# Moving nine value-projection halves and the weight reloads of the first attention stage of a fused layer kernel

## The diff under test

In `act_first`, ScalarE's absolute value of a weight piece stands ahead of the two attention evictions of the block, and the activation `act_q` stands between them. Of V of sequence 1, the second halves of nine blocks leave their place in the block loop: block 1 and block 3 are computed at the loop's end (positions "in" and "tail"), block 4 in the landmark step ("lm"), and 5, 7, 9, 10, 11 and 13 in the third stage of sequence 1, after the steps (pair, quarter) that `V_LATE` names. In the third stage VectorE evicts them, at the other positions ScalarE. Wk and Wq, which were loaded again by GpSimd's casting DMA from float32 for sequence 1, are stored as bf16 after the first cast and loaded again as bf16 by SyncE; the stores of WqT and Wo move into the third stage of sequence 0. The eight loads of plain weights in the prologue go out one block earlier. At the end of the third stage of sequence 1 the first half of the spilled w1 is loaded after four head pairs of `pe_a1`, the second after all eight. The diff, without the parts that only adapt counts:

```diff
@@ -46,19 +46,23 @@
 NPART = 4
 POLY = [(0, 1), (2,), (3, 4), (5,), (), (), ()]
 N_SP1 = 8
-PLAIN = {2: (4,), 5: (5,), 8: (6,), 9: (7,), 10: (8,), 11: (9,), 12: (10,), 13: (11,)}
+PLAIN = {1: (4,), 4: (5,), 7: (6,), 8: (7,), 9: (8,), 10: (9,), 11: (10,), 12: (11,)}
...
-BO0 = [(0,), (1,), (2, 3)]
+BO0 = [(0,), (1, 2), (3,)]
...
+V_LATE = [{},
+          {"in": (1, 0), "tail": (3, 5), "lm": (4, 2), (0, 3): (5, 5), (0, 4): (7, 7),
+           (1, 0): (9, 5), (1, 3): (10, 6), (2, 0): (11, 6), (4, 0): (13, 6)}]
+V_LATE_B = [[b for b, bank in late.values()] for late in V_LATE]
...
+
+
+def v_units():
+
+    out = []
+    for s in range(NSEQ):
+        for b in range(NB):
+            for h in range(2):
+                if h == 0 or b not in V_LATE_B[s]:
+                    n = len(out)
+                    out.append((s, b, h, 7 if s else n % 4))
+                if s and (b, h) == (NB - 2, 0):
+                    out.append((s, V_LATE[s]["in"][0], 1, V_LATE[s]["in"][1]))
+            if s and b == NB - 2:
+                out.append((s, V_LATE[s]["tail"][0], 1, V_LATE[s]["tail"][1]))
+        for pos, (b, bank) in V_LATE[s].items():
+            if pos not in ("in", "tail"):
+                out.append((s, b, 1, bank))
+    return out
+
+
+V_UNITS = v_units()
+V_INDEX = {u[:3]: n for n, u in enumerate(V_UNITS)}
+
+
+def v_late(s, pos):
+
+    if pos not in V_LATE[s]:
+        return 2 * NB * (s + 1)
+    return V_INDEX[s, V_LATE[s][pos][0], 1] + 1
+
+
+V_ALL = [v_late(s, (4, 0)) for s in range(NSEQ)]
+V_ACT = [2 * NB, v_late(1, "lm")]
+
+
+def v_last_on(bank, n):
+
+    return max([m + 1 for m in range(n) if V_UNITS[m][3] == bank], default=0)
 
 
 class Own:
@@ -171,7 +214,7 @@
         self.w1_sp = self.dram("w1_sp", [128, N_SP1 * 1024], BF16)
         self.w2_sp = self.dram("w2_sp", [128, NPC * 1024], BF16)
         self.wb_sp = {n: self.dram(n + "_sp", [128, KC * D], BF16)
-                      for n in ("WqT", "Wo")}
+                      for n in ("WqT", "Wo", "Wk", "Wq")}
 
     def on_chip(self):
         nc = self.nc
@@ -354,8 +397,13 @@
             self.sp_abs_load(sp, k)
         sp.wait_ge(S["ln_q"], NB)
         sp.dma_start(out=self.blk, in_=self.blk_d).then_inc(S["blk"], 16)
+        sp.wait_ge(S["wf_cv"], 4 * NPART)
+        sp.dma_start(out=self.wb_sp["Wk"], in_=self.slot[1]).then_inc(S["wb_st1"], 16)
+        sp.dma_start(out=self.wb_sp["Wq"], in_=self.slot[0]).then_inc(S["wb_st0"], 16)
         for k in range(N_ABS0 + 2, N_ABS3 + 2):
             self.sp_abs_load(sp, k)
+            if k == 15:
+                self.sp_copy_out(sp, "WqT", self.slot[1], "w_qt", "wb_st1")
             if k == 3:
                 self.sp_inv(sp, 0)
             if k == 9:
@@ -367,6 +415,7 @@
         sp.wait_ge(S["blk"], 16)
         sp.wait_ge(S["inv_st"], 16)
 
+        self.sp_copy_out(sp, "Wo", self.slot[0], "w_o", "wb_st0")
         sp.wait_ge(S["g_ps"], NPAIR)
         self.sp_ln(sp, 1, 2)
         for i in range(NB + 2):
@@ -375,10 +424,10 @@
             self.sp_ln(sp, 1, i + 3)
             if i + N_ABS3 + 2 < 2 * NPC:
                 self.sp_abs_load(sp, i + N_ABS3 + 2)
-            if i == 2:
-                self.sp_copy_out(sp, "WqT", self.slot[1], "w_qt", "wb_st1")
-            if i == 5:
-                self.sp_copy_out(sp, "Wo", self.slot[0], "w_o", "wb_st0")
+            if 0 <= i - 8 < NPART:
+                self.sp_copy_in(sp, "Wk", self.slot[1], "w_k", "wb_st1", i - 8)
+            if 0 <= i - 12 < NPART:
+                self.sp_copy_in(sp, "Wq", self.slot[0], "w_q", "wb_st0", i - 12)
         for k in (0, 1):
             self.sp_tern_load(sp, k)
         self.sp_at_wait(sp)
@@ -402,17 +451,16 @@
         sp.wait_ge(S["blk"], 32)
         for i in range(2):
             sp.wait_ge(S["xq_st%d" % i], 16 * NB)
+        for i in range(2):
+            sp.wait_ge(S["wt_st%d" % i], 16 * N_SP1 // 2)
+        sp.wait_ge(S["a1_ps"], 3 * NPAIR)
+        self.sp_w1(sp, 0)
         sp.wait_ge(S["o_ps"], NSEQ * NPAIR)
         self.sp_xq(sp, 0)
+        sp.wait_ge(S["a1_ps"], 4 * NPAIR)
+        self.sp_w1(sp, 1)
+        sp.wait_ge(S["zt_ps"], 2)
         self.sp_invbc(sp, 0)
-        sp.wait_ge(S["zt_ps"], 2)
-        sp.wait_ge(S["a1_ps"], 4 * NPAIR)
-        for i in range(2):
-            sp.wait_ge(S["wt_st%d" % i], 16 * N_SP1 // 2)
-        for i in range(2):
-            sp.dma_start(out=self.slot[1][:, i * 4096:(i + 1) * 4096],
-                         in_=self.w1_sp[:, i * 4096:(i + 1) * 4096]
-                         ).then_inc(S["w1_ld"], 16)
         for k in (NPC, NPC + 1):
             self.sp_tern_load(sp, k)
         for k in range(NPC - 1):
@@ -470,6 +518,11 @@
             sp.dma_start(out=self.xq_sp[s * NT + t][:, tb, :],
                          in_=self.xqst[g % 2]).then_inc(S["xq_st%d" % (g % 2)], 16)
 
+    def sp_w1(self, sp, i):
+        c = slice(i * 4096, (i + 1) * 4096)
+        sp.dma_start(out=self.slot[1][:, c], in_=self.w1_sp[:, c]
+                     ).then_inc(self.S["w1_ld"], 16)
+
     def sp_copy_out(self, sp, name, src, sem, done):
         S = self.S
         sp.wait_ge(S[sem], 16 * NPART)
@@ -479,8 +532,9 @@
 
         S = self.S
         if part == 0:
-            sp.wait_ge(S[done], 16)
-            sp.wait_ge(S["kl_ps"], 2)
+            sp.wait_ge(S[done], 32)
+            if name in ("WqT", "Wo"):
+                sp.wait_ge(S["kl_ps"], 2)
         c = slice(2 * part * D, (2 * part + 2) * D)
         sp.dma_start(out=dst[:, c], in_=self.wb_sp[name][:, c]
                      ).then_inc(S[sem], 16)
...
@@ -706,22 +760,17 @@
 
     def pe_v(self, pe, s, b, half):
         S = self.S
-        g = s * NB + b
-        n = 2 * g + half
+        n = V_INDEX[s, b, half]
+        bank = V_UNITS[n][3]
         if half == 0:
             pe.wait_ge(S["wv_cg"], 4)
             pe.wait_ge(S["wv_ca"], 1)
             pe.wait_ge(S["wv_cd"], 1)
-            pe.wait_ge(S["ln_ex"], g + 1)
-        if s:
-            bank = 7
-            pe.wait_ge(S["v_ev"], n)
-            if half == 0:
+            pe.wait_ge(S["ln_ex"], s * NB + b + 1)
+            if s:
                 pe.wait_ge(S["xl"], NB + min(b + 2, NB))
-        else:
-            bank = n % 4
-            if n >= 4:
-                pe.wait_ge(S["v_ev"], n - 3)
+        if v_last_on(bank, n):
+            pe.wait_ge(S["v_ev"], v_last_on(bank, n))
         for kc in range(KC):
             ins = pe.matmul(self.pb[bank],
                             self.xn_block(b, kc),
@@ -730,6 +779,22 @@
                             start=(kc == 0), stop=(kc == KC - 1))
         ins.then_inc(S["v_ps"], 1)
 
+    def pe_v_late(self, pe, s, pos):
+        S = self.S
+        if pos in V_LATE[s]:
+            if pos == "in":
+                pe.wait_ge(S["l_exp"], 2 * NB)
+            elif pos == "tail":
+                pe.wait_ge(S["ln_ex"], 2 * NB)
+            elif pos == "lm" and s:
+                pe.wait_ge(S["l_cp"], NB)
+            elif pos == (1, 3):
+                pe.wait_ge(S["kbd"], 2 * (s + 1))
+                pe.wait_ge(S["iv_cp"], s + 1)
+            elif pos == (4, 0):
+                pe.wait_ge(S["p_nx"], s * ITERS + 3)
+            self.pe_v(pe, s, V_LATE[s][pos][0], 1)
+
     def pe_landmarks(self, pe, s):
         S = self.S
         pb = self.pb
@@ -738,11 +803,12 @@
             pe.wait_ge(S["wa_abs"], 2 * NPC)
             pe.matmul(pb[3][:, 0:2 * NPC], self.ones, self.absacc, start=True,
                       stop=True).then_inc(S["tot_ps"], 1)
+        self.pe_v_late(pe, s, "lm")
         pe.wait_ge(S["xlb"], s + 1)
         if s:
             pe.wait_ge(S["kt_cp"], 2 * NPAIR)
         else:
-            pe.wait_ge(S["v_ev"], 2 * NB)
+            pe.wait_ge(S["v_ev"], v_last_on(1, V_ACT[0]))
         for name, slot, bank, sem in (("w_q", 0, 0, "ql_ps"),
                                       ("w_k", 1, 1, "kl_ps")):
             if s:
@@ -758,12 +824,13 @@
                         self.xlb[:, kc * M:(kc + 1) * M],
                         start=(kc == 0), stop=(kc == KC - 1))
             ins.then_inc(S[sem], 1)
+        self.pe_v_late(pe, s, "a3")
         pe.wait_ge(S["qbd"], 2 * (s + 1))
         pe.wait_ge(S["kt_cp"], NPAIR * (s + 1))
         pe.wait_ge(S["ln_ex"], NB * (s + 1))
         pe.wait_ge(S["ln_eq"], NB * (s + 1))
         if s:
-            pe.wait_ge(S["v_ev"], 4 * NB)
+            pe.wait_ge(S["v_ev"], V_ACT[1] - 1)
             pe.wait_ge(S["l_cp"], NB)
         for pr in range(NPAIR):
             for h in range(2):
...
@@ -836,6 +904,10 @@
             pe.wait_ge(S["w2_ev"], k + 1)
             if it:
                 pe.wait_ge(S["u_ev"], k)
+            if it == 0:
+                pe.wait_ge(S["v_ev"], v_late(s, (2, 0)))
+            elif it == 3:
+                pe.wait_ge(S["v_ev"], V_ALL[s])
         else:
             pe.wait_ge(S["p_nx"], k + 1)
             if it == 0:
...
@@ -927,6 +1001,8 @@
                     pe.wait_ge(S["p3_exp"], 4 * (g - 1) + n4 + 1)
```

(86 more changed lines are left out.)

## What the kernel has to compute

```python
def _L0_attn_ref(x, Wk, Wq, Wv, Wo, bo):        # A = 1024, H = 16, HS = 64, M = 64, ITERS = 6
    k = split_heads(x @ Wk); q = split_heads(x @ Wq) / sqrt(HS); v = split_heads(x @ Wv)
    q_l, k_l = means of q and k over groups of L // M = 32 tokens       # landmarks
    s1 = softmax(q @ k_l.T)
    s2 = softmax(q_l @ k_l.T)
    s3 = softmax(q_l @ k.T)
    z_star = moore_penrose_pinv(s2, ITERS)
    out = s1 @ (z_star @ (s3 @ v))
    return merge_heads(out) @ Wo + bo

def _L0_ffn_ref(x, w1, conv_w, conv_b, w2):
    h = bit_linear(x, w1)            # activations rounded to 8 bits by row, weights to -1, 0, 1
    h = silu(depthwise_conv1d(h, conv_w, conv_b))      # 3 taps along the sequence
    return bit_linear(h, w2)

xn = _layernorm(x)                   # x: (16, 2048, 1024) float32
return x + _L0_attn_ref(xn, ...) + _L0_ffn_ref(xn, ...)
```

## The kernel as it stood

| what | value |
|---|---|
| median of 3 executions | 1681.79 us (1677.32 to 1904.04) |
| the profiled execution | 1675.59 us |
| its span on the slowest core (the eight: 1661.0 to 1674.0 us) | 1674.0 us |
| granted TensorE clock, mean of each core | 0.987 to 0.994 |
| TensorE matmuls busy | 1559.5 us, 93% |
| VectorE busy | 1272.1 us, 76% |
| ScalarE busy | 1137.5 us, 68% |
| GpSimd busy | 284.3 us, 17% |
| DMA | 214.13 MB, mean 128 GB/s |

### One profiled run, no edit

The page is one execution under the profiler, slowest core; times in us unless marked ns, Lnnn a source line. Parts: engine busy times, 40 slices in busy tenths (PEclk is TensorE's granted clock), DMA queues, the critical chain, the costliest instruction groups (busy, mean ns, idle before and its releaser), DMA issues.

```text
span 1674.0 us, 30474 instructions; the slowest of 8 cores (1661.0 to 1674.0 us)
## 1 busy us (share of the span) xinstructions
PE 1559.5 (93%) x10028; PEld 785.7 (47%) x10028; DVE 1272.1 (76%) x1781; ACT 1137.5 (68%) x1641; POOL 284.3 (17%) x294
## 2 busy tenths in 40 slices
PE   4888888999978778999999999999999999999998
PEld 2554654445445554544444444444444444444443
DVE  6855667767455566889789898898898988988970
ACT  4765456777645565888787776876877767768761
POOL 4632311112103312222000100011001000110001
PEclk9999999999999999999999999999999999999999
DMA  7974773899636785444735617446256064461513
GB/s 239 223 201 147 188 197 126 252 259 241 156 122 202 208 159 196 160 154 153 223 63 74 101 14 104 67 56 99 36 73 104 14 103 68 55 98 36 71 26 51
DMA packets 67913, 214.13 MB, mean 128 GB/s; under 512 B 7696, under 2 KB 14256, under 8 KB 61616
## 3 DMA queue, kind: packets, MB, share of 16 engines
q0 software_dynamic: 25920, 73.41, 28.4%
q1 hardware_dynamic: 41840, 138.78, 27.2%
HBM read 168.11 MB, written 86.00 MB: 152 GB/s over the span
## 4 chain that ended last, share of the span: by engine, by line
PE 77%; DVE 8%; DMA 6%; issue 4%; ACT 4%; POOL 0%; DVEq 0%; SPq 0%; ACTq 0%; POOLq 0%
PE pp L1217 26%; PE pp L1207 25%; PE pp L1028 5%; PE pp L992 5%; PE pp L931 4%; PE pp L726 4%; DMA xq_sp<-rs 1%; DMA rs<-x 1%; PE pp L851 1%; DMA wr<-w1T 1%; DMA wr<-w_sp 1%; DVE rs L1699 1%; PE pp L857 1%; DMA ag<-Wk 1%; PE pp L1008 1%
## 5 line engine op out<-in xcount | busy, mean ns | idle before, releaser
L1207 PE MATMUL pp<-rs,wr 128*128 128x512 bf16 x2048 | 483.6, 381 | 3.8 <-DMA wr<-w_sp 3.6
L1217 PE MATMUL pp<-wr,ag 128*128 128x512 fp8e4 x2048 | 478.3, 380 | 3.5 <-ACT ag L2218 3.5
L1207 PEld LDWEIGHTS pp<-rs,wr 128*128 128x128 fp8e4 x2048 | 200.6, 98 | 249.3 <-issue 12.0
L1217 PEld LDWEIGHTS pp<-wr,ag 128*128 128x128 bf16 x2048 | 200.7, 98 | 245.6 <-issue 7.3
L2285 ACT ACTIVATE rs<-rs,cb_sb,cw_sb 128x512 f32<-128x512 f32 x256 | 194.6, 807 | 78.7 <-DVE rs L1798 78.0
L1798 DVE TENSOR_TENSOR rs<-pp,rs 128x1024 f32<-128x1024 f32 x128 | 156.6, 1223 | 54.7 <-PE pp L1207 51.6
L2409 POOL DMA_DIRECT2D out<-rs x64 | 55.7, 1002 | 759.8 <-ACT rs L2239 752.7
L1756 DVE SCALAR_TENSOR_TENSOR rs<-rs,cw_sb 128x512 f32<-128x512 f32 x256 | 179.9, 744 | 1.2 <-ACT rs L2285 1.2
L2251 ACT ACTIVATE hx<-rs 128x512 f32<-128x512 f32 x224 | 139.3, 628 | 47.4 <-DVE rs L1769 44.2
L1769 DVE SCALAR_TENSOR_TENSOR rs<-rs,cw_sb 128x512 f32<-128x512 f32 x224 | 157.7, 745 | 0.0
L1874 DVE TENSOR_TENSOR rs<-hx,pp 128x1024 int16<-128x1024 f32 x128 | 145.5, 1214 | 14.8 <-PE pp L1174 14.8
(11 more groups left out here) (194 smaller groups left out, 1919.4 us busy)
## 6 DMA issues: line engine op xcount, KB each, us to landing
wr<-w1T SPq DMA_DIRECT2D x32, 1024.0 KB, 7.1
wr<-w2T SPq DMA_DIRECT2D x18, 1024.0 KB, 8.1
rs<-x SPq DMA_DIRECT2D x32, 512.0 KB, 8.8
out<-rs POOLq DMA_DIRECT2D x64, 256.0 KB, 5.7
wr<-w2T POOLq DMA_DIRECT2D x14, 1024.0 KB, 7.2
out<-x POOLq DMA_DIRECT2D x7, 2048.0 KB, 16.8
out<-bo POOLq DMA_DIRECT2D x7, 2048.0 KB, 24.9
out<-rs SPq DMA_DIRECT2D x18, 512.0 KB, 5.3
```

Of the source, the lines that this page charges most:

```text
L1207: ins = pe.matmul(self.pb[bank], self.w1f[:, kc * DH + hc * 128: kc * DH + hc * 128 + 128], xq[:, kc], start=(kc == 0), stop=(kc == KC - 1))
L1217: return pe.matmul(self.pb[bank], self.h2q[:, hc * TT + tb * 128:hc * TT + tb * 128 + 128], self.w2_of(hc, half), start=(hc == 0), stop=(h ...
```

## Timing with the edit

Run time went up by 0.96%.

| | before | after |
|---|---|---|
| median | 1682.74 us | 1696.74 us |
| all executions | 1677.32 to 1904.04 us | 1692.8 to 1698.7 us |
| profiled execution | 1675.59 us | 1695.14 us |
| TensorE matmuls busy | 1559.5 us | 1558.7 us |
| ScalarE busy | 1137.5 us | 1136.7 us |

The kernel became slower: the ratio of its time to that of before is 1.0096, 95% interval 1.0076 to 1.0116, about 16 us. Some executions are slow ones, in the experiments with a lower granted clock on the cores of one die or both; they, and that of 1904.04 us, are left out of the ratios. The forecast was 10 us faster, with a range that ended at 1680 us.

The account below looks back on a forecast made before the run. The prediction took TensorE to bound the first stage's block loop. Its terms, -11 (loop) + 3.5 (halves returning) - 3 (w1 wait), summed to -10.5 us from about 1677: 1667 us, range 1654 to 1680.

Parts of the forecast that it names:

- TensorE sets the loop's pace: First stage's block loop: TensorE, busy 39.42 of 40 us, sets the pace, so work taken off it shortens the loop.
- the smaller terms: Block loop: two halves moved to its end, perhaps 1 us more; 3 us off, with ScalarE stalls against halved reload bytes.
- partly in gaps there: End of the first stage: two late halves fall partly into short gaps between the last transposes, perhaps 1 us gained.
- the moved stores fall where the DMA engines have room: Prologue: the 4 MB of stores fall where DMA has room and cost nothing.
- the halves of V mostly fit into TensorE's gaps: Where the seven halves return: most of their 13 us of TensorE work should fit into its idle gaps.
- the 3.5 us that the forecast gave back: Where the seven halves return: those not fitting gaps, and VectorE's evictions, give back 3 to 4 us, summed as +3.5.
- Loading the spilled w1 early: At the end: the single 3.6 us wait for spilled w1 mostly goes, as half is loaded earlier; 3 us gained.
- The strongest way to the other side: Late pieces stall ScalarE's evictions in every block, the third stage stretches by 13 us, the loop's gain goes: 1690 us.

## Looking back

### Why the prediction was wrong

The kernel was forecast to gain 10 us and lost about 16. Three things made it slower, each in a stage of its own, and only the first is the change's main idea. The main cause of the wrong forecast is the block loop, which was to get 11 us shorter and got 4.8 us longer. The slowdown itself is that and two transfers that moved with it: weight stores in the third stage of sequence 0 (8.5 us), and a bias addition at the end of sequence 1, where the stage grew by 5.2 us. The prologue's 3.6 us stay open.

**Main cause in the block loop: the moved halves of V had been cover, not load.** The forecast said that TensorE sets the loop's pace, as it is busy for 39.42 of 40 us, and that seven halves of V, 1.9 us each, taken off it shorten the loop by 13 us, 11 with the smaller terms. That step failed: in these blocks it took the time of a piece of work for the time that the piece costs. A block of the changed kernel that lacks its second half, TensorE and then ScalarE in order of time (start, duration, instruction, idle time before it):

```profile
375.24 1.89 PE L775 MATMUL pp<-wr,hx 128*128 128x512 bf16 x8
376.97 0.61 PE L756 MATMUL pp<-idb_sb,rs 128*128 128x128 bf16 x8
377.42 0.61 PE L1089 MATMUL pp<-idb_sb,rs 128*128 128x128 bf16 x8
...
379.97 5.30 PE L1109 MATMUL pp<-ag,rs 128*128 128x512 bf16 x16 [1.95 <-ACT rs L2194]
```

```profile
377.79 1.02 ACT L2040 COPY rs<-pp 128x1024 bf16<-128x1024 bf16 x1
378.69 1.03 ACT L2194 COPY rs<-pp 128x1024 bf16<-128x1024 bf16 x1
```

The attention matmuls (L1109) need ScalarE's copy (L2194) of the transposes (L1089), and ScalarE first has to copy the other transposes (L2040). That takes 2 us from the transposes on. In the kernel before, the second half of V, 1.9 us, stood exactly there. The same place in it (V is L726, the transposes L1008, the attention matmuls L1028):

```profile
376.54 1.89 PE L726 MATMUL pp<-wr,hx 128*128 128x512 bf16 x8
378.26 0.61 PE L702 MATMUL pp<-idb_sb,rs 128*128 128x128 bf16 x8
378.71 0.61 PE L1008 MATMUL pp<-idb_sb,rs 128*128 128x128 bf16 x8
379.25 1.89 PE L726 MATMUL pp<-wr,hx 128*128 128x512 bf16 x8
381.28 3.61 PE L1028 MATMUL pp<-ag,rs 128*128 128x512 bf16 x16
```

```profile
379.02 1.01 ACT L1945 COPY rs<-pp 128x1024 bf16<-128x1024 bf16 x1
379.93 1.02 ACT L2085 COPY rs<-pp 128x1024 bf16<-128x1024 bf16 x1
```

The second half of V began at 379.25 us there and ran while both copies did. So each half taken out became a wait of 1.9 to 2.1 us, and the period of a block stayed at 12.2 to 12.5 us, with one half or two (but for the slow blocks below). TensorE's waits for this copy grew from 3 to 4 us to about 21. With the nine halves put back in place, the waits fell to 3.1 us and the loop from 211.3 to 205.6 us. With the first half of V moved into the gap instead, the same work took 201.5 us and the period of such a block 11.4 to 11.8 us, though ScalarE had as much to do, so its load doesn't set the pace. With ScalarE's old order alone put back the waits stayed at 21.4 us and the time at 1.0088 of before, so its order wasn't the cause.

**The loop even got longer, by 4.8 us, mostly through the clock.** In the block above the attention matmuls took 5.30 us instead of 3.61. The windows before, in and after it (the last numbers are the granted clock, the DMA share and GB/s):

```profile
372.00:378.00 6.00, 6.00 (x40) 3.13 (x38) 3.18 (x5) 3.21 (x7) 0.80 (x1) 1.00 0.70 201
380.00:383.00 3.00, 3.00 (x8) 1.11 (x9) 2.65 (x4) 1.62 (x2) 0.00 (x0) 0.51 0.76 288
383.00:389.00 6.00, 6.00 (x42) 2.99 (x41) 1.63 (x4) 3.56 (x5) 0.00 (x0) 0.96 0.35 94
```

The granted clock is at its lower level, 1.2 instead of 2.4 GHz, right behind the wait of 1.95 us. The Trainium skill, "TensorE: Matmul & The Clock Gate", Part 1, describes these two levels, the lower one for an engine that has been idle; the trace has both, 1.00 ahead of the wait and 0.51 behind it. Such a block is 1.7 us longer than the others. Before there was one in the loop on every core, with the change three, and one again with the halves in place: 2 x 1.7 = 3.4 of the 4.8 us. Most of the rest is the loop's end, to which two of the halves went. The forecast had them partly in gaps there, for a gain of 1 us; from the start of the sixteenth block to the next stage it took 20.7 us before, 22.2 with the change and 19.3 with all halves in their old places.

**Third stage of sequence 0: 8.5 us, where the forecast had nothing.** It held that the moved stores fall where the DMA engines have room and cost nothing, and it looked at the 4 MB of Wk and Wq, not at the 4 MB of WqT and Wo that had moved too. That step failed as well. The store of WqT was issued at 232.1 us, the last piece of Wo at 245.4 us; a piece of Wo took 13.5 us to land (median) instead of 8.7, and TensorE stood still for 6.1 us before the first product with it. In the 14 us behind the issue of that last piece the DMA share was 0.95, against 0.46 before the change. With all weight traffic as before this stage took 147.4 us instead of 155.1, and the kernel 1.0033 of before. With the stores of WqT and Wo put back, and the early ones of Wk and Wq kept, it took 149.3 and the DMA share behind the last piece was 0.42, so the store of WqT is 5.8 us of it; the other 1.9 us came back only when the stores of Wk and Wq were gone too. The Trainium skill, "DMA: Bandwidth & Descriptors", section "Queues, rings and completion order", says that a DMA engine takes turns between the queues it has work for, packet by packet. The store of WqT (SyncE's queue) and the loads of Wo (GpSimd's) were in flight together, and the longer landing times fit this; the turns themselves are not to be seen in a run here.

**Third stage of sequence 1: 5.2 us, for another reason than forecast.** That the halves of V mostly fit into TensorE's gaps there was right: with the bias table as before, this stage holds seven of them and takes 165.4 us, 1.8 less than before the change, with 148.4 us up to the eighth product against 147.0. With the halves back in the loop the stretch up to the seventh product took 143.0 us, with them here 142.9. So the 3.5 us that the forecast gave back for them were too many. Loading the spilled w1 early was to save 3 us. The wait of 3.6 us did go, and the stretch behind the eighth product fell from 20.2 to 16.0 us, but only in part for this reason: with w1 loaded late again it was 17.4 us, and with w1 early and the bias table as before 16.9, with waits of 2.4 to 3.8 us for w1 on three of the eight cores. The load itself is thus worth between 1.4 us and 3.3. What was left out is the one-line table that issues the addition of the bias to rows 256 to 383 a step earlier. The last piece of w1T, which the ternary rounding needs, then came late, 17.8 us after its issue where the median is 7.3:

```profile
634.41 1.28 DVE L1655 TENSOR_SCALAR wr<-wr,cell 128x2048 int16<-128x2048 f32 x1 [8.15 <-DMA wr<-w1T]
...
636.21 0.60 DVE L1691 TENSOR_SCALAR rs<-pp,cell 64x64 f32<-64x64 f32 x2 [0.17 <-DVE cell L1686]
```

VectorE runs in order, so the small scaling behind it (L1691), for which TensorE's next transposes wait, stood 8.15 us too, and TensorE 9.22 us. Putting back this table, together with that of the prologue's plain weights, which acts 500 us earlier, took the step from the seventh to the eighth product from 14.4 to 5.9 us, and VectorE's wait for w1T there from 5.1 to 13.8 us over the cores to 0.5 to 4.1 (0.4 to 5.6 before the change). Loading w1 late again left it at 11.2, hardly less than in the kernels that load it early (11.8 to 15.2). That the bias additions are the cause is shown; that they act by sharing the DMA engines with this piece is argued from their issue times (two at 612.3 us, the piece at 616.6 us).

**The prologue** grew by 3.6 us in the profiled executions, where the forecast had nothing. With the loads of the plain weights or all weight traffic as before it took 1.5 or 1.6 us less, but 1.3 us less too with only ScalarE's order put back, which acts later, and it ranges over 85 to 95 us among the cores of one kernel, so the cause stays open.

**The strongest way to the other side** that the forecast named, late weight pieces stalling ScalarE's evictions in every block and so bringing 1690 us, didn't happen, though the time came out near: in the first stage ScalarE's attention evictions waited for TensorE (7.6 us in all), and it waited for no piece.

### What to carry to other kernels

An engine that is busy for 98% of a loop needn't get faster when work is taken off it: ask what each of its instructions covers. Before moving a piece of work, look at what its engine waits for next, and whether that would be ready if the piece weren't there; if the chain over the other engines is as long as the piece, its place is worth more than its time. And a transfer moved into a stretch with spare DMA share can still delay the one piece that an in-order engine needs at the end of a stage; look up the last load that each stage waits for, small tables included.

### What the runs showed of the hardware

A single wait of TensorE of about 2 us between stretches of full work was in some blocks followed by a stretch at the lower granted clock (0.51 in the window above), in others not: with nine such waits in the first stage, of 1.9 to 2.1 us, there were two more slow blocks on every core than without them, each 1.7 us longer. With nine waits of 1.1 to 1.5 us in their place there was none more. So a wait of 2 us can cost nearly twice its length, but mostly doesn't.
